# A graph attention layer on one core: x's transposes one window further ahead in the sort, two-part DMAs for the last 106 rows, and additions three tiles behind in pass 2

## The edit

The products of x's windows stay in their units. Transposes, copies, statistics, roots and normalised rows move one window further ahead: unit part 0 of window w now transposes and copies window w + 1 (windows 0 and 1 in the first), takes the statistics of window w + 2, part 1 takes the root of w + 2, and `ln_out` of w + 2 moves from part 1 to part 2. Each DMA of a 106-row window is issued as one of 96 rows and one of 10. In pass 2 `p2_ya` runs three tiles behind `p2_pv` instead of two, and ACT's evictions of one-hots stand at tiles 5 and 7 of 8 instead of 2 and 5. The 16-bit builds of one-hots are the same in both kernels.

```diff
+        def cuts(w):
+            return ((0, 96), (96, 106)) if w == W - 1 else ((0, 128),)
@@ SP: load_x; the stores of q, k, v, f_load and f_store are cut the same way
-                e.dma_start(xin[w % 3][0:n, :], x[128 * w:128 * w + n, :]).then_inc(s_x[w % 3], 16)
+                for p0, p1 in cuts(w):
+                    e.dma_start(xin[w % 3][p0:p1, :], x[128 * w + p0:128 * w + p1, :]).then_inc(s_x[w % 3], 16)
@@ POOL, ACT, DVE: ahead of pass 1
-                q.wait_ge(s_st[i], 16 * W)
+                q.wait_ge(s_st[i], 16 * W + 16)
@@ ACT: unit
+                if part == 1 and w + 2 < W:
+                    ln_root(w + 2)
                 if part == 0:
-                    if w + 1 < W:
-                        ln_root(w + 1)
-                    n = rows_of[w]
-                    q.wait_ge(s_pt, w + 1)
-                    q.wait_ge(s_pj, 3 * (w - 2) + 3)
-                    e.copy(xT[w % 2][:, :, 0:n], BK[3][:, :].rearrange("p (c n) -> p c n", c=4)[:, :, 0:n]).then_inc(s_xT, 1)
+                    for v in ((0, 1) if w == 0 else (w + 1,)):
+                        if v < W:
+                            n = rows_of[v]
+                            q.wait_ge(s_pt, v + 1)
+                            q.wait_ge(s_pj, 3 * (v - 2) + 3)
+                            e.copy(xT[v % 2][:, :, 0:n], BK[3][:, :].rearrange("p (c n) -> p c n", c=4)[:, :, 0:n]).then_inc(s_xT, 1)
                     return
@@ ACT: at c == 32
                     ln_root(0)
+                    ln_root(1)
@@ ACT: pass 2
-                if r_ == 2 and 0 <= h_ + 1 < NH:
+                if r_ == 5 and 0 <= h_ + 1 < NH:
                     p2_ohe(h_ + 1, 0)
-                if r_ == 5 and 0 <= h_ + 1 < NH:
+                if r_ == 7 and 0 <= h_ + 1 < NH:
                     p2_ohe(h_ + 1, 1)
@@ DVE: ln_stats, unit, and at c == 32
-                q.wait_ge(s_x[w % 3], 16 * (w // 3 + 1))
+                q.wait_ge(s_x[w % 3], 16 * (w // 3 + len(cuts(w))))
...
-                if part == 0 and w + 1 < W:
-                    ln_stats(w + 1)
-                if part == 1 and w + 1 < W:
-                    ln_out(w + 1)
+                if part == 0 and w + 2 < W:
+                    ln_stats(w + 2)
+                if part == 2 and w + 2 < W:
+                    ln_out(w + 2)
...
                     ln_stats(0)
+                    ln_stats(1)
                     ln_out(0)
+                    ln_out(1)
@@ DVE: pass 2
-                if 0 <= s - 2 < T:
-                    p2_ya(s - 2)
+                if 0 <= s - 3 < T:
+                    p2_ya(s - 3)
@@ PE: unit
+                if part == 0:
+                    for v in ((0, 1) if w == 0 else (w + 1,)):
+                        if v < W:
+                            n = rows_of[v]
+                            q.wait_ge(s_lnd, v + 1)
+                            q.wait_ge(s_xT, v)
+                            for c in range(4):
+                                ins = e.transpose(BK[3][:, 128 * c:128 * c + n], xin[v % 3][0:n, 128 * c:128 * c + 128], ident[0:n, 0:n])
+                            ins.then_inc(s_pt, 1)
+                    return
```

More of the change, by code:

```diff
@@ L366, in unit @@
                     q.wait_ge(s_cv, 10)
-                e.dma_start(OUTS[m][128 * w:128 * w + n, :], stg[m][0:n, :]).then_inc(s_st[i % 3], 16)
+                for p0, p1 in cuts(w):
+                    e.dma_start(OUTS[m][128 * w + p0:128 * w + p1, :], stg[m][p0:p1, :]).then_inc(s_st[i % 3], 16)
             q.wait_ge(s_bias, 1)
@@ L500, in f_load @@
             def f_load(w):
-                n = rows_of[w]
                 q.wait_ge(s_out[w // 2 % 4], 32 * (w // XR))
-                e.dma_start(xr[w % XR][0:n, :], x[128 * w:128 * w + n, :]).then_inc(s_xt[w // 2 % 4], 16)
+                for p0, p1 in cuts(w):
+                    e.dma_start(xr[w % XR][p0:p1, :], x[128 * w + p0:128 * w + p1, :]).then_inc(s_xt[w // 2 % 4], 16)
             def f_store(w):
-                n = rows_of[w]
                 q.wait_ge(s_res, w + 1)
                 q.wait_ge(s_xs, w + 1)
-                e.dma_start(out[128 * w:128 * w + n, :], xr[w % XR][0:n, :]).then_inc(s_out[w // 2 % 4], 16)
+                for p0, p1 in cuts(w):
+                    e.dma_start(out[128 * w + p0:128 * w + p1, :], xr[w % XR][p0:p1, :]).then_inc(s_out[w // 2 % 4], 16)
             for w in range(XR):
@@ L521, in _ @@
             for g in range(G - 4, G):
-                q.wait_ge(s_out[g % 4], 32 * (g // 4) + 16 * len(pair(g)))
+                q.wait_ge(s_out[g % 4], 32 * (g // 4) + 32)
         @block.gpsimd
@@ L1315, in f_x1 @@
                 q.wait_ge(s_fo, w + 1)
-                q.wait_ge(s_xt[w // 2 % 4], 32 * (w // XR) + 16 * len(pair(w // 2)))
+                q.wait_ge(s_xt[w // 2 % 4], 32 * (w // XR) + 32)
                 e.tensor_tensor(xx[0:n, :], xx[0:n, :], BK[1 + k][0:n, :], ALU.add).then_inc(s_x1, 1)
@@ L1513, in unit @@
                 w, part = pv_unit(u)
-                n = rows_of[w]
[L1515 to L1521, removed]
+                if part == 0:
[8 more added lines that the diff above has]
+                    return
+                n = rows_of[w]
                 m = part - 1
```

## The program it belongs to

```python
def gnn(x, rows, cols, att_bias, ...):
    q, k, v = (x @ Wq + bq), (x @ Wk + bk), (x @ Wv + bv)      # each as (n, 8, 64)
    logits = einsum('ehd,ehd->eh', q[rows] / 8, k[cols]) + att_bias
    p = exp(logits - segment_max(logits, rows)[rows])
    att = p / segment_sum(p, rows)[rows]
    y = segment_sum(att[:, :, None] * v[cols], rows)
    return y.reshape(n, 512) @ Wo + bo

x = x + gnn(layernorm(x), (src, dst), edge_attr_8, ...)
x = x + ffn(layernorm(x))       # small gated network on a few decoded features
```

## Where the time went without the edit

| | us |
|---|---|
| median of 3 runs (lowest to highest) | 4067.05 (4061.17 to 4068.73) |
| the profiled execution's own time | 4067.57 |
| its span, first to last instruction | 4065.8 |
| PE busy in the span | 3293.8 (81%) |
| DVE busy | 3054.7 (75%) |
| POOL busy | 2629.5 (65%) |
| ACT busy | 1574.7 (39%) |
| mean granted TensorE clock | 0.918 |

### Its profile

How to read it: one execution, slowest core, us unless ns; L and a number is a source line. 1 busy time by engine, 2 the same in 40 slices (tenths; PEclk the granted TensorE clock), 3 DMA queues, 4 the chain that set the end, 5 groups by cost and what they waited for, 6 DMA issues and landing times. The chain is left out here.

```text
span 4065.8 us, 46879 instructions
## 1 busy us (share of the span) xinstructions
PE 3293.8 (81%) x12499; PEld 1768.7 (44%) x12499; DVE 3054.7 (75%) x7927; ACT 1574.7 (39%) x3864; POOL 2629.5 (65%) x2586
## 2 busy tenths in 40 slices
PE   5798888888905777777777688888888888899998
PEld 3455444444402222222222265666665665344443
DVE  7676666666626999999999888888888888656554
ACT  5433333332302222222222276666666666322222
POOL 4377777777766777777777777777777777111110
PEclk8899888888958999999999989999999999999998
DMA  4243333333347777777777877777777777311110
GB/s 145 86 127 104 106 103 100 102 105 105 89 155 217 231 227 229 229 229 229 229 225 228 199 207 226 219 225 228 221 223 223 221 222 210 82 47 47 52 42 36
DMA packets 280166, 663.65 MB, mean 163 GB/s; under 512 B 85022, under 2 KB 88934, under 8 KB 279652
## 3 DMA queue, kind: packets, MB, share of 16 engines
q0 software_dynamic: 158144, 443.77, 38.7%
q1 hardware_dynamic: 115416, 204.10, 15.7%
q10 hardware_dynamic: 6348, 12.80, 0.9%
HBM read 599.96 MB, written 60.50 MB: 162 GB/s over the span
## 5 line engine op out<-in xcount | busy, mean ns | idle before, releaser
L1660 PE MATMUL banks<-R,small 128*128 128x260 f32 x3328 | 912.9, 415 | 177.5 <-DVE R L1256 154.0
L576 POOL DMA_INDIRECT R<-v_scratch,dstS x832 | 874.2, 1051 | 260.9 <-issue 179.6
L565 POOL DMA_INDIRECT R<-k_scratch,dstS x832 | 832.1, 1000 | 291.1 <-issue 266.1
L1602 PE MATMUL banks<-R,small 128*128 x1664 | 818.2, 628 | 219.7 <-DVE R L1113 184.5
L551 POOL DMA_INDIRECT rec_scratch<-R,small x782 | 783.0, 1001 | 283.0 <-issue 237.6
L1660 PEld LDWEIGHTS banks<-R,small 128*128 128x128 f32 x3328 | 609.0, 199 | 431.5 <-DVE R L1256 338.9
L737 ACT ACTIVATE R<-R 128x65 f32<-128x65 f32 x2496 | 666.9, 340 | 313.5 <-DMA R<-v_scratch,dstS 310.1
L1529 PE MATMUL banks<-R 128*128 128x512 f32 (+1 forms) x1176 | 607.8, 665 | 63.3 <-ACT R L603 63.1
L1602 PEld LDWEIGHTS banks<-R,small 128*128 128x128 f32 x1664 | 300.7, 195 | 697.9 <-issue 697.9
L1269 DVE TENSOR_TENSOR R<-R,banks 128x520 f32 x832 | 571.8, 687 | 41.3 <-PE banks L1660 35.5
L1113 DVE TENSOR_TENSOR R<-banks,R 128x1024 f32<-128x1024 f32 x416 | 503.8, 1211 | 118.6 <-DMA R<-k_scratch,dstS 80.2
(11 more groups left out here) (223 smaller groups left out, 3231.3 us busy)
## 6 DMA issues: line engine op xcount, KB each, us to landing
rowR<-lo_sorted SPq DMA_DIRECT2D x104, 512.0 KB, 5.9
rowR<-lo_rows SPq DMA_DIRECT2D x97, 256.0 KB, 3.9
R<-src_rows SPq DMA_DIRECT2D x97, 256.0 KB, 3.5
R<-in_x_dram SPq DMA_DIRECT2D x96, 256.0 KB, 2.9
R<-k_scratch,dstS POOLq DMA_INDIRECT x832, 3.9
R<-v_scratch,dstS POOLq DMA_INDIRECT x832, 3.9
rec_scratch<-R,small POOLq DMA_INDIRECT x782
v_scratch<-R SPq DMA_DIRECT2D x48, 260.0 KB
```

The costliest lines, as they stand in the source:

```text
L565: e.indirect_dma_start(Kr[t // 2 % (KR // 2)][:, 512 * (t % 2):512 * (t % 2) + 512], None, Kd, bass.IndirectOffsetOnAxis(ap=dstS[:, t:t + ...
L576: e.indirect_dma_start(Vr[t % VR], None, Vd, bass.IndirectOffsetOnAxis(ap=dstS[:, t:t + 1], axis=0), bounds_check=last_node, oob_is_err=Fa ...
L1602: e.matmul(QB[t // 2 % 3][:, 512 * (t % 2):512 * (t % 2) + 512], ohT[(t // 8) % 2][:, t % 8, :], Qall[:, bass.ds(e.snap(win[t % 16], min_v ...
L1660: ins = e.matmul(YB[t % 3][:, 512 * i:512 * i + 260], o, Vr[t % VR][:, 260 * i:260 * i + 260], start=True, stop=True)
```

## Forecast, written ahead of the run

POOL's back-to-back indirect DMAs were taken to set the pace, except in PE's output stage. Terms 0 - 3.1 - 0.5 + 0.9 + 0 - 3.8 = -6.5 us took 4067.05 to 4060.6; range 4046 to 4068, forecast's own 4052 to 4067.

## Measured

New time over old: 0.9963, so close to no change.

The changed kernel took 4054.21 us (median of 7 runs, 4050.78 to 4059.37); the kernel before, beside it, 4068.73 (7 runs). The ratio is 0.9963, 95% interval 0.9949 to 0.9976: some 15 us faster, where 6.5 were forecast. The median lies inside the forecast's own range of 4052 to 4067. In a later comparison, with everything some 6 us slower, the two stood at 4059.87 and 4074.96, ratio 0.9964 (0.9948 to 0.9979).

The account below looks back on a forecast made before the run.

Parts of the forecast that it names:

- POOL's chain is the bound: Sort and pass 2: POOL issues indirect DMAs back to back, each with a 0.30 us gap, and sets the pace.
- The histogram: Histogram: four extra PE transposes and an eviction wait, some 2 us, are covered by a DMA wait; 0, bounds -1 to +1.
- The start of the sort: Sort start: first scatter 1.9 us later, but ninth at 183.8 instead of 186.87; -3.1 us, bounds -4 to +2.
- The start of pass 2: Start of pass 2: one eviction fewer ahead of PE's fourth tile lets a gather come earlier; -0.5 us, bounds 0 and -1.25.
- The tail of pass 2: End of pass 2: one addition more follows the last product; +0.9 us, bounds 0.5 and 1.3.
- The middle of pass 2: Middle of pass 2: PE starts a tile one addition, 0.69 us, later, but the ring isn't full; 0.
- where the additions' wait goes: Pass 2: additions' 35.5 us wait for PE falls well; products' wait for gathered rows rises by nearly as much.
- The lengthened gathers: Pass 2: 42 us of gather lengthening stays under shifted product phase; 0, bounds -8 and +8, the largest unknown.
- phase helps: Rival, pass 2: fewer gathers start inside products; a fifth of 42 us gone gives 4052, a third 4047; chance 0.28.
- The 106-row DMAs: Last store at the end: split in two, its wait falls from 6.2 to about 2.1-2.4 us; -3.8, bounds -4.2 and -2.5.

Follow-up runs that it names:

- the lag alone: Kernel before with only DVE's additions of pass 2 moved to three tiles behind the products: 4063.54 us beside 4067.09, ratio 0.9993.
- the parts: Kernel before (4066.73 us) with one part each: pass 2 order and evictions 4063.69, transposes ahead 4063.77, split 106-row DMAs 4060.61.
- the second pair: The unaltered changed kernel run again beside the kernel before on one chip: 4059.87 us against 4074.96, ratio 0.9964 (0.9948 to 0.9979).
- the short product: Changed kernel with DVE's product of pass 2 over one head instead of five: 4021.56 us, ratio 0.9888 to the kernel before.
- the early root and the memsets: Changed kernel with ACT's root ahead of its copy and two DVE memsets per tile of pass 2: 4050.60 us, ratio 0.9942 to the kernel before.

## Looking back

### Why the prediction came out low

It had the right bound and the right places. Its terms add up to less than half of the gain, and the one that failed is one that it had put at 0.

- **POOL's chain is the bound**: shown. With four fifths of DVE's product left out, POOL's idle time didn't move, and the time fell by what the gathers no longer took.
- **The histogram, 0**: no cost of the change shows; the 1.9 us in the pair of profiles go with the clock of single executions, as above.
- **The start of the sort, -3.1**: in the pair of profiles the first scatter came 1.8 later against the histogram's end (1.9 said), the ninth 10.7 after the first (10.5 said), which makes -2.9. In the mean of eight kernels with the part and ACT's root as in the change, the first comes 2.6 later and the ninth 1.9 sooner than in four without the part: the term is -1.9, with a first delay 0.7 larger and a gain behind it 0.5 smaller than forecast. The absolute times, 173.3 and 183.8 by the forecast, were 171.26 and 181.97, with the histogram's end 1.9 sooner.
- **The start of pass 2, -0.5**: POOL's idle time in pass 2 fell by 0.3.
- **The tail of pass 2, +0.9**: from the start of the last product to that of the last addition it took 2.2 before and 3.1 after; from the last gather to the last addition, in the mean of three kernels without the lag and five with it, 1.3 longer.
- **The middle of pass 2, and where the additions' wait goes**: the wait for PE fell as said, from 35.5 to 19.8, but it didn't come back ahead of the products (125.4 to 128.2). Most of it went into DVE's own issue ahead of the additions (4.7 to 15.9).
- **The lengthened gathers, 0: the step that failed.** The prediction reasoned that "products that follow a wait and products that don't are hit about alike", and so that a shift of phase would leave the sum. The two orders aren't hit alike: with the lag the gathers hardly meet the second scan and the subtraction any more, and meet fewer products. The rival "phase helps", at 0.28, is what happened. By the profiles it is worth 7 to 8 us, its lower price of a fifth of 42 and the edge of the forecast's bounds; by the times of the lag alone it is 4 to 5. Its size between these stays open. That only products lengthen gathers was wrong too: builds, scan and subtraction were over a fourth of it (11.7 of 42.3).
- **The 106-row DMAs, -3.8**: the last wait fell from 6.2 to 1.8 and the end by 3.65. The Trainium skill (DMA: Bandwidth & Descriptors, section "Why a DMA increments its semaphore by 16 and not by 1") was cited for it, and the trace agrees: in every kernel with the cut the wait is 1.5 to 1.9 us, and in the trace's records of single transfers the 106 rows moved two at a time in the mean, over 5.4 us, before, and ten at a time over 1.2 us after.

The sum by the profiles is -1.9 in the sort, -8.4 + 1.3 in pass 2 and -3.65 at the end, together -12.7, against 12 from the parts and 15 from the pairs. With the 3 to 4 us net that the times of the lag alone give for pass 2, it is some 9. Both lie within the interval of the second pair, and what makes up the rest to 15 is not shown.

### What to carry to other kernels

Where POOL issues indirect DMAs back to back, read the spread of their durations against what DVE had just started: an instruction with two SBUF operands, or a 16-bit compare like the build here, can hold each up until shortly before its own end. That cost depends on the phase of a repeating pattern, so treat an edit that shifts DVE's order there as one with a real term of either sign, worth a bound of a fifth of the whole lengthening and one cheap trial with a shifted order. A difference between two profiles is no measure of such a term. Even the means of three and five profiles gave more than the times of the lag alone bear out, so compare the profiled execution with its kernel's median first.

### What the runs showed of the hardware

- An indirect DMA on POOL that starts 0.05 to 0.36 us after a 128x325 f32 product of two SBUF operands (0.49 us) is held to that point, then takes its 1.00 us. At 128x260 (0.42 us) the point is 0.29 and at 128x65 (0.22 us) 0.09, each 0.13 us before the product's recorded end.
- A 128x1024 bf16 compare of 0.48 us costs up to 0.25 us in the same way, and with a product right behind it up to 0.7 in the kernels without memsets.
- Two memsets of 65 ns per tile in DVE's stream brought the ratio to the kernel before from 0.9963 and 0.9964 to 0.9945 and 0.9947. With four it was 0.9955, which its interval doesn't tell from 0.9964.
- The four runs with the short product lay within 3.6 us, 4019.54 to 4023.11; the fifteen of the kernel before beside it within 15. Whether the spread between executions comes from these collisions stays open, as the six runs with the early root and the memsets lay within 3.4 us too (4049.30 to 4052.67), with collisions of some 30 us.
- SP waits 6.2 us for a last store of 106 rows, which move two at a time, and 1.8 for the same rows as 96 and 10, which move ten at a time in the mean.
- The end of the histogram moved between 134.9 and 139.4 us with the granted TensorE clock from 60 to 140 us, 0.94 to 0.87, in kernels whose work for PE there differs by four transposes at most.
